# Weights loaded from GpSimd's DMA queue, and the first norm's deviations formed by TensorE and squared by ScalarE

## The edit

The weights' load moves from SyncE's queue, where it stood between the halves of x, to GpSimd's queue, behind the making of the identity. For the first norm of half 0 alone, a new matrix off_group (identity minus the group mean) gives the deviations in a TensorE product ahead of the group means; ScalarE squares them, and VectorE only copies the group means. The combining of the weights is split: its two 128-column products stand ahead of the variance's product, the four one-column products behind it and behind two keep_clock matmuls, in a bank of their own. ScalarE copies AM before the root, no longer after it. ScalarE does the square between the first two tiles of half 1.

```diff
         def _(sp):
             for k in range(K):
                 sp.dma_start(tile(x_nat[0], k), tile(x_n[0], k)).then_inc(x_in[0][k], 16)
-            sp.dma_start(w_sb[:, :], weights).then_inc(w_in, 16)
             for k in range(K):
                 sp.dma_start(tile(x_nat[1], k), tile(x_n[1], k)).then_inc(x_in[1][k], 16)
...
                                    pattern=[[-1, C]], channel_multiplier=1).then_inc(consts, 1)
+                pool.dma_start(w_sb[:, :], weights).then_inc(w_in, 16)
                 pool.memset(ones[:, :], 1.0)
...
-                last.then_inc(consts, 1)
+                step(last)
+                pool.tensor_tensor(off_group[:, :], ident[:, :], mean_of_group[:, :], ALU.subtract).then_inc(consts, 1)
...
+            def first_spread():
+                act.wait_ge(group_psum[0][0], 1)
+                act.activation(spread[0][0][:, :], bank("q", 0, 1)[:, 0:BH], ACT.Square).then_inc(spread_done[0][0], 1)
+
             def vectors_done():
-                o = own[1]
-                act.copy(u_kq[:, :], o[:, 2 * C:2 * C + 2])
-                act.copy(bqbk[:, :], o[:, 2 * C + 3:2 * C + 4])
-                act.activation(cv[:, :], o[:, 2 * C + 2:2 * C + 3], ACT.Identity, bias=vec[:, BO:BO + 1]).then_inc(cv_done, 1)
+                o = bank("q", 0, 2)
+                act.wait_ge(small_psum, 1)
+                act.copy(u_kq[:, :], o[:, 0:2])
+                act.copy(bqbk[:, :], o[:, 3:4])
+                act.activation(cv[:, :], o[:, 2:3], ACT.Identity, bias=vec[:, BO:BO + 1]).then_inc(cv_done, 1)
...
             evacuate("xT", xT, 0)
             weights_transposed()
-            evacuate("xT", xT, 1, range(0, 2))
+            evacuate("xT", xT, 1, range(0, 1))
+            first_spread()
+            evacuate("xT", xT, 1, range(1, 2))
+            weights_done()
             roots(0, 0)
-            weights_done()
             normalise(0, xT, xhat, 0, range(0, 1))
             vectors_done()
...
                 pe.matmul(o[:, 0:C], qT_w, kT_w, start=True, stop=True)
-                pe.matmul(o[:, C:2 * C], vT_w, w_sb[:, WO], start=True, stop=True)
-                pe.matmul(o[:, 2 * C:2 * C + 1], kT_w, qkv_bias[:, 0:1], start=True, stop=True)
-                pe.matmul(o[:, 2 * C + 1:2 * C + 2], qT_w, qkv_bias[:, 1:2], start=True, stop=True)
-                pe.matmul(o[:, 2 * C + 2:2 * C + 3], w_sb[:, WO], qkv_bias[:, 2:3], start=True, stop=True)
+                pe.matmul(o[:, C:2 * C], vT_w, w_sb[:, WO], start=True, stop=True).then_inc(AM_psum, 1)
+
+            def combine_small():
+                o = take_bank("q", 0, 2)
+                qT_w, kT_w = wgT[:, 0:C], wgT[:, C:2 * C]
+                pe.matmul(o[:, 0:1], kT_w, qkv_bias[:, 0:1], start=True, stop=True)
+                pe.matmul(o[:, 1:2], qT_w, qkv_bias[:, 1:2], start=True, stop=True)
+                pe.matmul(o[:, 2:3], w_sb[:, WO], qkv_bias[:, 2:3], start=True, stop=True)
                 pe.wait_ge(wide_done, 1)
-                pe.matmul(o[:, 2 * C + 3:2 * C + 4], qb_wide[:, :], qkv_bias[:, 1:2], start=True, stop=True).then_inc(AM_psum, 1)
+                pe.matmul(o[:, 3:4], qb_wide[:, :], qkv_bias[:, 1:2], start=True, stop=True).then_inc(small_psum, 1)
 
             def group_means(n, h):
                 o, m = own[h], mv[n][h]
                 pe.wait_ge(mv_done[n][h], 1)
+                if (n, h) == (0, 0):
+                    pe.matmul(take_bank("q", 0, 1)[:, 0:BH], off_group[:, :], m[:, :, 0], start=True, stop=True)
                 pe.matmul(o[:, GROUP_MV], mean_of_group[:, :], m[:, :, :], start=True, stop=True).then_inc(group_psum[n][h], 1)
 
             def group_variance(n, h):
                 pe.wait_ge(spread_done[n][h], 1)
+                if (n, h) == (0, 0):
+                    pe.wait_ge(first_mv_copied, 1)
...
             group_means(0, 0)
-            keep_clock("q", 0, 0, 3)
+            combine_weights()
             group_variance(0, 0)
-            keep_clock("q", 0, 0, 1)
-            combine_weights()
+            keep_clock("q", 0, 0, 2)
+            combine_small()
             load_transposed(1, range(2, K))
             keep_clock("q", 0, 0, 3)
...
             def squared_deviations(n, h):
                 dve.wait_ge(group_psum[n][h], 1)
                 d = spread[n][h][:, :]
                 o = own[h][:, GROUP_MV].rearrange("c (b s) -> c b s", s=2)
+                if (n, h) == (0, 0):
+                    dve.tensor_copy(group_mv[n][h][:, :, :], o).then_inc(first_mv_copied, 1)
+                    return
...
             squared_deviations(0, 0)
+            dve.wait_ge(first_mv_copied, 1)
```

More of the change, by code:

```diff
@@ L116, in build @@
         mean_of_group = sb("mean_of_group", [C, C])
+        off_group = sb("off_group", [C, C])
         mask = sb("mask", [P, P])
@@ L151, in build @@
         bias_done, cv_done = sem("bias_done"), sem("cv_done")
+        small_psum, first_mv_copied = sem("small_psum"), sem("first_mv_copied")
         STAGES = ("xT", "q", "v", "mix", "x1", "y", "o")
@@ L508, in queries @@
                     o = take_bank("q", h, k)
+                    if (h, k) == (0, 2):
+                        pe.wait_ge(cv_done, 1)
                     pe.matmul(o[:, :], AM[:, 0:C], tile(xhat[h], k), start=True, stop=True).then_inc(made["q"], 1)
```

## The program it belongs to

```python
def _gn(v, G=32, eps=1e-05):
    g = v.reshape(B_, H_, W_, G, C_ // G)
    m = jnp.mean(g, axis=(1, 2, 4), keepdims=True)
    s = jnp.var(g, axis=(1, 2, 4), keepdims=True)
    return ((g - m) / jnp.sqrt(s + eps)).reshape(v.shape)

def _L0_conv_ref(x, gamma, beta, wq, bq, wk, bk, wv, bv, wo, bo):
    mean = jnp.mean(x, axis=(1, 2), keepdims=True)
    var = jnp.var(x, axis=(1, 2), keepdims=True)
    xn = (x - mean) * jax.lax.rsqrt(var + EPS) * gamma + beta
    q, k, v = xn @ wq + bq, xn @ wk + bk, xn @ wv + bv
    attn = softmax(einsum('bid,bjd->bij', qf, kf) * scale)   # i, j: rows; d: width and channels
    return x + einsum('bij,bjd->bid', attn, vf) @ wo + bo

x = x + _L0_conv_ref(_gn(x), ...)
x = x + tanh(_gn(x) @ W + b)
```

## Baseline

| | |
|---|---|
| median of 3 runs | 66.13 us (65.64 to 66.23) |
| profiled execution | 66.08 us, span 64.3 us |
| busy: PE, DVE, ACT, POOL | 90%, 73%, 57%, 58% |
| granted TensorE clock, mean | 0.995 |
| chain of waits: PE, DVE, ACT | 67%, 17%, 7% of the span |
| x tile: from issue to landing, median | 5.8 us |
| weights: from issue to landing | 5.9 us |

### Its profile

One profiled execution on the slowest core, in us unless ns is written; L12 is line 12 of the kernel. 1 busy time (PEld: TensorE's weight loads), 2 busy tenths in 40 slices (PEclk: granted clock), 3 DMA queues, 4 the chain that ended last, 5 costly groups with the idle time before them and its releaser, 6 DMA issues.

```text
span 64.3 us, 1221 instructions
## 1 busy us (share of the span) xinstructions
PE 58.0 (90%) x382; PEld 44.9 (70%) x382; DVE 47.2 (73%) x201; ACT 36.5 (57%) x76; POOL 37.2 (58%) x62
## 2 busy tenths in 40 slices
PE   1999989899999899999999999999999999999500
PEld 0339549497449799899844999999953775977400
DVE  0598669689899679986999543563899679976530
ACT  0703634719996089967048400869927899754400
POOL 5870030209899899301998999796077999600000
PEclk9999999999999999999999999999999999999998
DMA  0689993000000000000000000000000004084872
GB/s 0 189 222 270 314 396 120 0 0 5 0 10 0 0 0 0 0 0 5 0 0 10 5 0 0 0 0 0 0 0 5 0 0 163 0 308 177 327 255 83
DMA packets 2750, 4.61 MB, mean 72 GB/s; under 512 B 436, under 2 KB 695, under 8 KB 2743
## 3 DMA queue, kind: packets, MB, share of 16 engines
q1 hardware_dynamic: 2592, 4.52, 21.0%
q10 hardware_dynamic: 150, 0.01, 0.1%
HBM read 2.43 MB, written 2.10 MB: 70 GB/s over the span
## 4 chain that ended last, share of the span: by engine, by line
PE 67%; DVE 17%; ACT 7%; issue 2%; POOL 1%; DVEq 1%; POOLq 0%
PE ring L540 11%; PE ring L457 9%; PE ring L574 9%; PE ring L527 7%; PE own L516 6%; PE ring L509 5%; PE ring L553 5%; DVE stats L651 5%; PE ring L567 3%; PE own L567 3%; DVE xhat L694 3%; ACT xT L354 2%; ACT xhat L387 2%; DVE mv L657 2%; PE own L496 2%
## 5 line engine op out<-in xcount | busy, mean ns | idle before, releaser
L574 PE MATMUL ring<-idle 128*128 128x512 bf16 x23 | 7.8, 467 | 1.4 <-POOL idle L248 1.4
L293 POOL TENSOR_SCALAR base<-xT,base_affine 128x256 f32<-128x256 f32 x16 | 8.6, 553 | 0.2
L516 PEld LDWEIGHTS own<-xhat,qT 128*128 128x128 f32 x64 | 7.8, 192 | 1.0 <-issue 0.7
L516 PE MATMUL own<-xhat,qT 128*128 128x128 f32 x64 | 8.4, 280 | 0.0
L527 PE MATMUL ring<-AM,xhat 128*128 128x128 f32 x64 | 7.9, 278 | 0.0
L651 DVE BATCH_NORM_STATS2 stats<-xT 128x6 f32<-128x128 f32 x32 | 6.7, 277 | 1.5 <-ACT xT L354 1.5
L540 PE MATMUL ring<-probsT,v_nat 128*128 128x128 f32 x64 | 7.6, 277 | 0.0
L527 PEld LDWEIGHTS ring<-AM,xhat 128*128 128x128 f32 x64 | 7.5, 193 | 0.0
L540 PEld LDWEIGHTS ring<-probsT,v_nat 128*128 128x128 f32 x64 | 7.3, 192 | 0.0
L509 PE MATMUL ring<-xhat,AM 128*128 128x512 f32 x16 | 7.3, 596 | 0.0
L346 ACT ACTIVATE qT<-ring,u_kq 128x512 f32<-128x512 f32 x8 | 5.3, 694 | 3.4 <-PE ring L509 3.4
(11 more groups left out here) (119 smaller groups left out, 106.9 us busy)
## 6 DMA issues: line engine op xcount, KB each, us to landing
x_nat<-x_dram SPq DMA_DIRECT2D x8, 256.0 KB, 5.8
out_dram<-y_nat SPq DMA_DIRECT2D x7, 256.0 KB, 3.0
w_sb<-weights_dram SPq DMA_DIRECT2D x1, 320.0 KB, 5.9
out_dram<-y_nat SPq DMA_DIRECT2D x2, 128.0 KB, 2.2
b<-bias_dram ACTq DMA_DIRECT2D x1, 1.5 KB
vec<-vectors_dram ACTq DMA_DIRECT2D x1, 3.5 KB, 4.0
```

Of the source, the lines that this page charges most:

```text
L293: last = pool.tensor_scalar(of_image(base[h], b), of_image(xT[h], b), base_affine[h][:, 0, b:b + 1], base_affine[h][:, 1, b:b + 1], ALU.mu ...
L516: pe.matmul(o, col(qT[h], w), col(xhat[h], w), start=(w == 0), stop=(w == W - 1))
L574: pe.matmul(o[:, :], idle[:, 0:P], idle[:, :], start=True, stop=True)
```

## A guess before measuring

Up to 18 us a chain from half 0's last tile to half 1's statistics was taken to bound the kernel, behind 28 us TensorE; 66.13 - 0.3 + 0.5 gave about 66.3 us, range 65.4 to 67.2.

## On the chip

The kernel now needs 1.0% more time.

| | before | after |
|---|---|---|
| median of 12 runs | 66.25 us | 66.72 us |
| ratio | | 1.0105, 95% interval 1.0077 to 1.0134 |
| profiled execution | 66.08 us, span 64.3 us | 67.46 us, span 65.7 us |
| busy: PE, DVE, ACT, POOL | 90%, 73%, 57%, 58% | 89%, 72%, 56%, 59% |

The changed kernel is slower by 1.05%, about 0.7 us. Each ratio is formed from the fast runs of both kernels alone, so it can differ from the quotient of the medians. The profiled execution lies above the median; TensorE's granted clock fell for part of 14 to 20 us in it, to 0.72 on average.

What follows compares the result with a forecast made beforehand.

Steps and rivals of the forecast that it cites:

- the 1% called no change: Whole kernel: time within 1% of before, chance 0.48; faster by over 1% 0.2, slower by over 1% 0.32.
- the weights ahead of the tile that the chain waits for: Half 0's last tile: weights share the DMA engines, tile up to 0.9 us later; counted as 0.5 us lost.
- the new deviations put at next to nothing: Half 0's first norm: variance's product starts at about the same time, 12.64 us before, despite products ahead; gains next to nothing.
- the gain of 0.3 us from the early AM: Start of normalising: ScalarE starts about 0.45 us sooner, capped by VectorE's 0.36 us idle; 0.3 us gained.

## Afterwards

### Why the range of the forecast held and one of its steps did not

The forecast was 66.3 us in a range of 65.4 to 67.2 us, about no change; measured were 66.72 us against 66.25 us, ratio 1.0105 (1.0077 to 1.0134), just beyond the 1% called no change, which had been given the best chance. That the time lies in the range says little for the steps: the range is 1.8 us wide, and the largest loss is none of the forecast's terms. Two causes make the loss, and the forecast had one of them.

**The main cause: a copy held behind a wait on ScalarE, which VectorE's order turned into a late variance.** The change puts ScalarE's square between its copies of half 1's tiles 0 and 1. The square waits for the group means, so ScalarE stands idle for 0.73 to 0.79 us and only then copies tile 1, which TensorE had made long before. VectorE takes two statistics of that tile ahead of the variance in its order; it waited 0.58 us for the copy, and variance, root and shift came late with it: from the copy of half 0's last tile to the shift the kernels with the held copy took 6.17 us, all others 5.69 to 5.80 us. With only the square moved behind both copies, the whole change went from ratio 1.0105 to 0.9993 (0.9955 to 1.0032), and the change with its weights' load put back on SyncE's queue, behind half 0, went from 1.0069 (1.0035 to 1.0104) to 0.9958 (0.9919 to 0.9996). That is 0.7 us each time. The profiles account for about 0.4 us of these 0.7 us; each difference of two ratios is uncertain by some 0.3 us, and what the rest is, is not settled.

**The second cause: the weights ahead of the tile that the chain waits for.** The forecast counted 0.5 us for it, between nothing and 0.9 us. The load alone moved to GpSimd's queue cost 0.74% (0.34% to 1.13%), 0.49 us. In the other direction, the load put back took 0.24 us off the whole change (1.0105 to 1.0069) and 0.23 us off the change with the square moved (0.9993 to 0.9958), each uncertain by 0.3 us or a little more. So the mechanism is shown, and its size in time is 0.2 to 0.5 us, with the 0.5 us counted at the upper end. The single profiles show a larger delay: the last tile was copied at 8.06 to 8.44 us with the weights behind it and at 9.05 to 9.36 us with them ahead, so by profiles alone this cause would be the larger of the two; the order given here is that of the timed runs. The DMA engines were busy before and stayed so (0.99 and 0.92 of the time from 6.4 to 8 us, 310 and 320 GB/s), and the last tile's transposes moved from 7.75 to 8.67 us, while the weights were used at 8.60 us instead of 8.69 us: the second queue brought a later tile and hardly earlier weights. In SyncE's own queue ahead of the last tile the weights cost as much, 66.77 us in all. The Trainium skill says the same in DMA: Bandwidth & Descriptors, section Issuing engines are not separate DMA queues: loads started by different engines run on the same 16 DMA engines and interleave, and only the time to issue them is saved. The traces here agree, with the 8.67 us of the last tile beside it.

**The step that failed: the new deviations put at next to nothing, because the variance's product would start at about the same time.** The product did: with the load put back it started at 12.50 us, before at 12.64 us. But VectorE's next instruction read it at 13.49 us instead of 13.14 us, and the square as placed cost the 0.7 us told above. The forecast followed which engine makes each step, and not what else stands between the steps in the order of each engine. In themselves the new deviations were worth what was forecast, nothing: with the load put back and the copy not held, the kernel took 66.01 us with the square on ScalarE and 65.92 us with the squares on VectorE.

**The step that held: the gain of 0.3 us from the early AM.** It was to come from ScalarE starting its images 0.45 us sooner, capped by VectorE's 0.36 us of idle time. In the traces ScalarE's first image starts 0.20 us behind the shift instead of 0.57 us, 0.37 us sooner, VectorE's wait of 0.36 us is gone, and from the shift to half 1's aggregate the kernels with the early AM take 4.88 to 4.90 us instead of 5.21 us, the changed kernel too. With the load put back and the copy not held the two kernels above are 0.28 and 0.44 us under the kernel before (ratios 0.9958 and 0.9933). The gain was there in the changed kernel; the held copy and the late tile outweighed it.

**What fell.** That the large weight products ahead of the variance make the loss is refuted by the two runs under the time before that have them; from the last tile's copy to the shift these take 5.75 and 5.79 us, the kernel before 5.79 us. That the second queue or GpSimd's issue is needed for the loss is refuted by a loss of the same size from SyncE's queue. A fall of TensorE's clock is not needed for the loss: a kernel with the weights ahead of the tile ran at a granted clock of 1.00 and took 66.87 us. The run that was meant to fill TensorE's gap with 4 more matmuls on an idle tile said little: they held up the tile themselves, until 9.18 us, and the kernel took 67.52 us.

### What to carry to other kernels

When an instruction that waits is put into the order of an engine, ask first what stands behind it and who waits for that, then what it saves: here 0.18 us of work placed one instruction too early cost about 0.7 us, more than the 0.3 to 0.4 us that the rest of the change gained. Work that is ready belongs ahead of the wait, in the idle time. A load that moves to another queue still shares the DMA engines; where these are full, look for the transfer that the chain waits for, and keep everything else behind it.

### What the runs showed of the hardware

Two things were not expected. The granted clock of TensorE can fall after the late tile: in the profiled execution of the changed kernel it was 0.94 from 11.2 to 16 us and 0.65 from 16 to 20 us, so for part of that time at the lower of its two levels, 1.2 GHz of 2.4. Eight transposes of half 1's tiles took 1.53 us instead of 1.07 us there, and three matmuls on the idle tile 1.49 us instead of 0.81 us. A mean granted clock of 0.974 was seen in 5 of the 53 executions of the five kernels with the weights ahead of the last tile; in the executions with the weights behind it whose clock was recorded it was never under 0.981. With the square moved and the load on GpSimd's queue it was 3 of 13 executions, which took 67.13 to 67.50 us where the other ten took 65.74 to 66.61 us. So the late tile has a second price, paid in some executions only. TensorE had been idle for 1.03 us before 8.67 us and 0.74 us before 12.54 us, but whether that is the reason is not shown: with the weights ahead in SyncE's queue it was idle for the same 0.74 us, before 12.23 us, and the clock stayed at 1.00.

A VectorE instruction of 128x8 elements took very different times. Timelines of the kernel before (first two lines) and of the change with its load put back (next two):

```profile
19.28 2.07 POOL L285 TENSOR_TENSOR base<-base 128x512 f32<-128x512 f32 x2
...
20.07 0.50 DVE L714 SCALAR_TENSOR_TENSOR base_affine<-rstd,ones 128x8 f32<-128x8 f32 x1
```

```profile
20.09 0.68 DVE L737 SCALAR_TENSOR_TENSOR base_affine<-rstd,ones 128x8 f32<-128x8 f32 x1
...
28.49 0.16 DVE L737 SCALAR_TENSOR_TENSOR base_affine<-rstd,ones 128x8 f32<-128x8 f32 x1
```

It took 0.50 to 0.70 us while GpSimd's additions ran, and 0.16 us in the second half of the batch, where none did. Whether GpSimd is the reason was not tried; in the runs with the early AM it was 0.2 us longer than before and took back a part of the gain.
